# A graph-attention and LSTM kernel: narrower gathers, pipelined projections, and a cell state taken through one activation a column

## The edit

Heads: the rows are stored and gathered without the columns of ones (256 values). The vectors `a_src` and `a_dst` are folded into eight more columns of the weight and the bias, so that the projection's matmul gives the scores too. Attention: the exponentials are written straight into the message tile, in the column behind each head's 64, and the message tile has two halves. Both projecting stages are written out instead of looped; a group is normalised and transposed while the one before is multiplied, and each block is stored by itself. The input projection adds the attention's result to x in one operation a head, and reorders the gates to i, f, g, o within its loads. LSTM: the first portion is now f and i with a true sigmoid, then g, then o. The cell is no longer formed ahead of its tanh: ScalarE's activation takes tanh(i*g + f*c) with i as its scale and f*c as its bias, one column at a time, and two Identity activations behind it write the cell. h is made one column at a time. A sigmoid stands ahead of the loop, and the matmuls that fill TensorE's waiting time are 256 columns wide instead of 512.

```diff
@@ the head projection
+def wh_rows(g):
+    return g["wh"].rearrange("n d -> (n d)")[0:NP * D].rearrange("(n d) -> n d", d=D)
...
-    with sp.Fori(0, NG) as i:
-        sp.wait_ge(evac, i * GB + 2 * GB)
-        sp.dma_start(g["wh"][ds(i * GN, GN), :].rearrange("(u p) d -> p u d", p=P), wh[:, :, :, :].rearrange("p u h d -> p u (h d)")).then_inc(stored, 16)
...
+    for i in range(NG):
+        for u in range(GB):
+            b = i * GB + u
+            sp.wait_ge(evac, b + 1)
+            sp.dma_start(wh_rows(g)[b * P:(b + 1) * P, :], wh[:, u, :]).then_inc(stored[u], 16)
...
-                m = nc.tensor.matmul(ps[4 + u % 4][:, 0:D], xt[:, c, u * P:(u + 1) * P], w[:, c, :], start=c == 0, stop=c == 1)
+                m = nc.tensor.matmul(ps[4 + b % 4][:, 0:W], xt[:, i % 2, c, u * P:(u + 1) * P], w[:, c, :], start=c == 0, stop=c == 1)
             m.then_inc(whole, 1)
-        pe.wait_ge(evac, i * GB + 2 * GB)
+            if u == AHEAD and i + 1 < NG:
+                turn(i + 1)
...
+    def evacuate(i, us):
+        for u in us:
+            b = i * GB + u
+            dve.wait_ge(whole, b + 1)
+            if i > 0:
+                dve.wait_ge(stored[u], 16 * i)
+            vec.tensor_tensor(wh[:, u, :], ps[4 + b % 4][:, 0:D], bias[:, 0:D], ALU.add).then_inc(evac, 1)
+            vec.tensor_tensor(g["AS"][:, b, :], ps[4 + b % 4][:, D:W], bias[:, D:W], ALU.add).then_inc(scored, 1)
...
-            for k, a in ((0, a_src), (1, a_dst)):
-                vec.tensor_tensor(prod[:, k, :].rearrange("p (h d) -> p h d", h=HEADS), wh[:, u, :, 0:HD],
-                                  a[:, :].rearrange("p (h d) -> p h d", h=HEADS), ALU.mult).then_inc(step, 1)
-            for k in range(2):
-                dve.wait_ge(step, i * (4 * GB) + (4 * u + k + 1))
-                out = g["AS"][:, ds(i * GB + u, 1), 0:HEADS] if k == 0 else ad[:, ds(i * GB + u, 1), :]
-                vec.tensor_reduce(out.rearrange("p a h -> p (a h)"), prod[:, k, :].rearrange("p (h d) -> p h d", h=HEADS),
-                                  AX.X, ALU.add).then_inc(step, 1)
-            dve.wait_ge(step, i * (4 * GB) + 4 * (u + 1))
...
+    for r, row in enumerate(rows):
+        for k, a in enumerate((a_src, a_dst)):
+            vec.tensor_tensor(prod[:, 2 * r + k, :], row[:, 0:D], a[:, :], ALU.mult).then_inc(multiplied, 1)
...
+    for r, row in enumerate(rows):
+        for k in range(2):
+            vec.tensor_reduce(row[:, D + k * HEADS:D + (k + 1) * HEADS], heads(prod[:, 2 * r + k, :]), AX.X, ALU.add).then_inc(folded, 1)
+    dve.wait_ge(folded, 6)
+    for i in range(NG - 1):
+        normalise(i + 1, lambda k: evacuate(i, range(0, 3)))
+        evacuate(i, range(3, GB))
+    evacuate(NG - 1, range(GB))
@@ the attention aggregation
-    rows = sb("at_rows", [P, U, W])
+    rows = sb("at_rows", [P, U, D])
     pick = sb("at_pick", [P, U, P])
     pick_t = sb("at_pick_t", [P, HU, P])
-    ex = sb("at_ex", [P, 2, HU, HEADS])
     z = sb("at_z", [P, 2, HU, HEADS])
-    msg = sb("at_msg", [P, HU, W])
+    msg = sb("at_msg", [P, 2, HU, HEADS, HD + 1])
     free = sb("at_free", [1, 1])
...
-    gather_rows(pool, nc, g, g["wh"], rows, idx, staged, summed)
+    gather_rows(pool, nc, g, wh_rows(g), rows, idx, staged, summed)
...
-        nc.scalar.activation(ex[:, h, :, :], z[:, h, :, :], ACT.Exp).then_inc(exped, 1)
+        act.wait_ge(summed, i * UP + (h + 1) * HP)
+        nc.scalar.activation(msg[:, h, :, :, HD], z[:, h, :, :], ACT.Exp).then_inc(exped, 1)
...
-                    m = nc.tensor.matmul(sums[k][:, 0:W], pick[:, h * HU + u, :], msg[:, u, :], start=u == 2 * k, stop=u == 2 * k + 1)
+                    m = nc.tensor.matmul(sums[k][:, 0:W], pick[:, h * HU + u, :], msg[:, h, u, :, :].rearrange("p h d -> p (h d)"), start=u == 2 * k, stop=u == 2 * k + 1)
...
-        vec.tensor_tensor(msg[:, q * GU:(q + 1) * GU, :].rearrange("p u (h d) -> p (u h) d", h=HEADS),
-                          rows[:, h * HU + q * GU:h * HU + (q + 1) * GU, :].rearrange("p u (h d) -> p (u h) d", h=HEADS),
-                          ex[:, h, q * GU:(q + 1) * GU, :].rearrange("p u (h a) -> p (u h) a", a=1).to_broadcast([P, GU * HEADS, HD + 1]),
-                          ALU.mult).then_inc(messaged, 1)
+        m = msg[:, h, q * GU:(q + 1) * GU, :, :].rearrange("p u h d -> p (u h) d")
+        vec.tensor_tensor(m[:, :, 0:HD], rows[:, h * HU + q * GU:h * HU + (q + 1) * GU, :].rearrange("p u (h d) -> p (u h) d", h=HEADS),
+                          m[:, :, HD:HD + 1].to_broadcast([P, GU * HEADS, HD]), ALU.mult).then_inc(messaged, 1)
@@ the LSTM input projection
+        for to, of in ((0, 0), (HD, 2 * HD), (2 * HD, HD), (3 * HD, 3 * HD)):
+            sp.dma_start(gates(tile)[:, :, to:to + HD], gates(src)[:, :, of:of + HD]).then_inc(loaded, 16)
+    for i in range(NG):
+        for u in range(GB):
+            sp.wait_ge(evac, i * Q + 2 * (u + 1))
+            sp.dma_start(g["xp"][(i * GB + u) * P:(i * GB + u + 1) * P, :], out[:, u, :]).then_inc(stored[u], 16)
...
+            if i * Q + q >= 4:
+                pe.wait_ge(evac, i * Q + q - 3)
...
+            if q == AHEAD and i + 1 < NG:
+                turn(i + 1)
...
-            vec.tensor_tensor(att[:, u, :].rearrange("p (h d) -> p h d", h=HEADS),
-                              g["NUM"][:, ds(i * GB + u, 1), :].rearrange("p a (h d) -> p (a h) d", h=HEADS)[:, :, 0:HD],
-                              den[:, ds(i * GB + u, 1), :].rearrange("p a h -> p h a").to_broadcast([P, HEADS, HD]), ALU.mult).then_inc(step, 1)
-        dve.wait_ge(step, i * per + (4 + GB))
-        for u in range(GB):
-            xb = g["X"][:, ds(i * GB + u, 1), :].rearrange("p a d -> p (a d)")
-            vec.tensor_tensor(xb, xb, att[:, u, :], ALU.add).then_inc(step, 1)
...
+            for h in range(HEADS):
+                x = g["X"][:, b, h * HD:(h + 1) * HD]
+                done(vec.scalar_tensor_tensor(out=x, in0=g["NUM"][:, b, h * (HD + 1):h * (HD + 1) + HD], scalar=den[:, b, h:h + 1], in1=x,
+                                              op0=ALU.mult, op1=ALU.add))
...
+        between(2)
...
+    for i in range(NG - 1):
+        normalise(i + 1, lambda k: evacuate(i, range(2 * k, 2 * k + 2)))
+        evacuate(i, range(6, Q))
+    evacuate(NG - 1, range(Q))
@@ the LSTM
-    R = 8
+    R, WAKE, WARM = 8, 256, 24
...
-            pool.wait_ge(f_act, i * PER + (k + 1))
-            nc.gpsimd.tensor_tensor(d1[:, 2:2 * SC:SC], tf[:, :], c_now, ALU.mult).then_inc(scan_in, 1)
+            pool.wait_ge(cell_ready, i * (2 * PER) + (2 * k + 2))
+            pool.wait_ge(fi_act, i * PER + (k + 1))
+            nc.gpsimd.tensor_tensor(kept_part[:, :], fi[:, k % 2, 1, :], cell[:, :], ALU.mult).then_inc(cell_in, 1)
...
+    for n in range(WARM):
+        for j in range(4):
+            nc.tensor.matmul(g["ps"][6][32 * j:32 * j + 1, 0:WAKE], wake[:, 0:1], wake[:, :], start=True, stop=True, tile_position=(0, 32 * j))
...
-            for bank, lo in ((banks_f[s], HD), (banks_ig[s], 0), (banks_o[s], HD)):
+            for bank, lo in ((banks_fi[s], 0), (banks_g[s], HD), (banks_o[s], HD)):
...
-                nc.tensor.matmul(g["ps"][6][32 * j:32 * j + 1, :], wake[:, 0:1], wake[:, :], start=True, stop=True, tile_position=(0, 32 * j))
-            pe.wait_ge(h_ready, i * PER + (k + 1))
-            v = (k - 1) % (2 * LU)
+                nc.tensor.matmul(g["ps"][6][32 * j:32 * j + 1, 0:WAKE], wake[:, 0:1], wake[:, :], start=True, stop=True, tile_position=(0, 32 * j))
+            for c in range(2):
+                pe.wait_ge(h_ready, i * (2 * PER) + (2 * k + c + 1))
+                for r, lo in ((0, 0), (1, HD)):
+                    for j in range(4):
+                        m = nc.tensor.matmul(banks_fi[s][32 * j:32 * j + 2, 0:HD], ht[:, v, c, 1 - r:3 - r], w[:, c, j, lo:lo + HD],
+                                             start=False, stop=(r, c) == (1, 1), tile_position=(0, 32 * j))
+            m.then_inc(gates_ready, 1)
             for c in range(2):
                 for j in range(4):
-                    m = nc.tensor.matmul(banks_f[s][32 * j:32 * j + 1, 0:HD], ht[:, v, c, 1:2], w[:, c, j, HD:2 * HD],
+                    m = nc.tensor.matmul(banks_g[s][32 * j:32 * j + 1, 0:HD], ht[:, v, c, 1:2], w[:, c, j, 2 * HD:3 * HD],
                                          start=False, stop=c == 1, tile_position=(0, 32 * j))
-            m.then_inc(gates_ready, 1)
-            for r, lo in ((0, 0), (1, 2 * HD)):
-                for c in range(2):
-                    for j in range(4):
-                        m = nc.tensor.matmul(banks_ig[s][32 * j:32 * j + 2, 0:HD], ht[:, v, c, 1 - r:3 - r], w[:, c, j, lo:lo + HD],
-                                             start=False, stop=(r, c) == (1, 1), tile_position=(0, 32 * j))
             m.then_inc(gates_ready, 1)
...
+    act.wait_ge(zeroed, 4)
+    nc.scalar.activation(tc[:, :], ht[:, 0, :, 1], ACT.Sigmoid)
     with act.Fori(0, N // PER) as i:
         for k in range(PER):
```

(162 more changed lines are left out.)

142 lines of the change are left out of this document (73 added, 69 removed).

## The computation

```python
# layer 3, on h = layernorm(x)
Wh = (h @ W.T + b).reshape(N, 4, 64)
alpha_src = einsum('nhd,hd->nh', Wh, a_src);  alpha_dst = einsum('nhd,hd->nh', Wh, a_dst)
e  = leaky_relu(alpha_src[src] + alpha_dst[dst], 0.2)
ex = exp(e - segment_max(e, src)[src])
x  = x + segment_sum(ex / segment_sum(ex, src)[src] * Wh[dst], src)
# layer 4, on h = layernorm(x)
x_proj = h @ W_ih.T + b_ih + b_hh
for t in range(6250):                       # h and c start at zero
    i, f, g, o = split(x_proj[t] + h @ W_hh.T, 4)
    c = sigmoid(f) * c + sigmoid(i) * tanh(g)
    h = sigmoid(o) * tanh(c)
```

## Where the time went without the edit

| What | us |
|---|---|
| Median of three runs | 23927.46 |
| The profiled execution: its own time | 23903.88 |
| The profiled execution: its span | 23901.7 |
| Head projection: first to last matmul (L741) | 5021.5 to 5213.0 |
| Attention: first to last matmul of the messages (L980) | 7430.9 to 9667.0 |
| Input projection: first to last matmul (L1083) | 9698.8 to 10053.4 |
| LSTM: first to last write of h (L1280), 6250 of them | 10076.6 to 23736.2 |
| LSTM, within a loop body: starts of h (L1280) of two steps in a row | 18000.65, 18002.76 |
| LSTM, across the end of a loop body: the same | 18009.10, 18011.94 |
| The ScalarE table load in between (L1226), start and duration | 18009.69, 1.28 |
| Head projection: five VectorE passes a block (L762, L767 twice, L772 twice), busy | 20.8, 20.8, 20.5, 20.1, 20.0 |
| The normalisation's VectorE passes in the head projection (L82, L102), busy | 16.7, 16.4 |
| Head projection: matmuls and transposes, busy on TensorE | 56.4, 22.7 |
| Input projection: matmuls and transposes, busy on TensorE | 187.0, 22.7 |
| Input projection: granted TensorE clock, 9850 to 9900 us | 0.77 of full |
| LSTM: granted TensorE clock, 10800 to 11000 us | 1.00 of full |
| Gathers of the first graph layer (rows of 256 values): 1664, busy on GpSimd | 1580.1 |
| Idle time ahead of them, most of it issue | 515.8 |

### One profiled run, no edit

The page is one execution under the profiler, slowest core; times in us unless marked ns, Lnnn a source line. Parts: engine busy times, 40 slices in busy tenths (PEclk is TensorE's granted clock), DMA queues, the critical chain, the costliest instruction groups (busy, mean ns, idle before and its releaser), DMA issues. The chain is left out here.

```text
span 23901.7 us, 1177828 instructions
## 1 busy us (share of the span) xinstructions
PE 18780.0 (79%) x481492; PEld 14256.9 (60%) x481597; DVE 11724.7 (49%) x41911; ACT 8977.6 (38%) x40782; POOL 7768.2 (33%) x12838
## 2 busy tenths in 40 slices
PE   0000555668887777699999999999999999999998
PEld 0000333433334666377777777777777777777776
DVE  7500333357776555444444444444444444444445
ACT  0000000128884111144444444444444444444443
POOL 4776777317777777100000000000000000000000
PEclk9999777779999888799999999999999999999999
DMA  1000333200002333200000000000000000000000
GB/s 37 1 12 30 105 104 105 48 13 2 2 2 58 99 100 100 63 2 2 2 2 2 2 2 2 2 2 2 2 2 2 2 2 2 2 2 2 2 2 12
DMA packets 370442, 557.76 MB, mean 23 GB/s; under 512 B 177610, under 2 KB 254830, under 8 KB 369006
## 3 DMA queue, kind: packets, MB, share of 16 engines
q0 software_dynamic: 263728, 458.62, 7.7%
q1 hardware_dynamic: 106686, 98.81, 1.3%
HBM read 496.64 MB, written 60.32 MB: 23 GB/s over the span
## 5 line engine op out<-in xcount | busy, mean ns | idle before, releaser
L1196 PE MATMUL banks<-ls_xp,ls_sel 128*128 128x64 f32 x37500 | 5508.2, 283 | 69.5 <-DVE ls_w L1262 18.2
L1183 POOL TENSOR_TENSOR ls_d<-ls_tf,ls_cell 128x2 f32<-128x2 f32 x6250 | 1239.8, 198 | 12429.9 <-ACT ls_tf L1226 12429.9
L1196 PEld LDWEIGHTS banks<-ls_xp,ls_sel 128*128 128x128 f32 x37500 | 4654.0, 191 | 840.0 <-issue 183.8
L1211 PE MATMUL banks<-ls_w,ls_ht 128*2 128x64 f32 x200000 | 3930.7, 219 | 0.0
L471 PE MATMUL banks<-ag_rows,ag_pick 128*128 128x256 f32 x3328 | 1207.1, 526 | 3123.1 <-DMA ag_rows<-y_table,ag_idx 3093.9
L1268 DVE STREAM_TRANSPOSE ls_f_cols<-banks 128x64 f32<-128x64 f32 x6250 | 1558.9, 249 | 3331.6 <-PE banks L1205 3331.6
L1226 ACT ACTIVATE ls_tf<-ls_f_cols 128x2 f32<-128x2 f32 x6250 | 1283.7, 205 | 4917.0 <-DVE ls_f_cols L1268 4910.0
L1211 PEld LDWEIGHTS banks<-ls_w,ls_ht 128*2 128x2 f32 x200000 | 3093.1, 85 | 0.0
L471 PEld LDWEIGHTS banks<-ag_rows,ag_pick 128*128 128x128 f32 x3328 | 832.5, 262 | 3497.5 <-DMA ag_rows<-y_table,ag_idx 2490.2
L1205 PE MATMUL banks<-ls_w,ls_ht 128*1 128x64 f32 x100000 | 2519.9, 218 | 369.8 <-DVE ls_ht L1280 369.8
L1216 PE MATMUL banks<-ls_w,ls_ht 128*2 128x64 f32 x100000 | 2534.6, 219 | 0.0
(11 more groups left out here) (271 smaller groups left out, 21510.3 us busy)
## 6 DMA issues: line engine op xcount, KB each, us to landing
ag_rows<-y_table,ag_idx POOLq DMA_INDIRECT x1664, 2.7
mx_rows<-alpha_dst_table,mx_idx POOLq DMA_INDIRECT x1664, 2.3
at_rows<-wh_table,at_idx POOLq DMA_INDIRECT x1664, 2.8
projections<-xp_out SPq DMA_DIRECT2D x7, 3584.0 KB, 10.4
rec_table<-st_rec,st_idx POOLq DMA_INDIRECT x1563, 2.1
ls_xp<-projections SPq DMA_DIRECT2D x1250, 20.0 KB
rec_table<-zero POOLq DMA_DIRECT2D x5, 2496.0 KB, 17.7
rec_part<-rec_table SPq DMA_DIRECT2D x5, 2496.0 KB, 20.1
```

Source lines behind the costliest of these rows:

```text
L1196: x = nc.tensor.matmul(bank[:, 0:HD], sel[:, u, :], xp[:, b, lo:lo + HD], start=True, stop=False)
L1211: m = nc.tensor.matmul(banks_ig[s][32 * j:32 * j + 2, 0:HD], ht[:, v, c, 1 - r:3 - r], w[:, c, j, lo:lo + HD], start=False, stop=(r, c) == ...
```

## A guess before measuring

The LSTM, a serial chain of 6250 steps, was taken to bound the kernel with 13660 of 23902 us. Terms of 750, 425, 120, 110 and 75 us sum to 1480 us, giving 22450 us, range 22200 to 22850 us.

## Measured

The edit saved 0.63% of the run time.

The kernel after takes 23777.09 us, the median of four runs (23775.82 to 23788.5), against 23929.81 us before in the same session (four runs). The ratio is 0.9937 with a 95% interval of 0.9922 to 0.9953. That is faster by 153 us, a tenth of the 1480 us forecast, and outside the range of 22200 to 22850 us. The profiled execution has a span of 23775.9 us.

The account below looks back on a forecast made before the run.

Parts of the forecast that it names:

- a shorter LSTM step: LSTM step within a loop body, 2.11 us: the column's tanh starts at 1.59 instead of 1.71, 0.12 us a step, 750 us.
- table loads that leave the loop: Head of every LSTM loop body: if tanh shares the sigmoid's table, the loads go, about 0.68 us times 625, 425 us.
- the two projections: Input projection overlapped, from 355 to near 235 us, 120 less; head projection drops four of five VectorE passes, 110 less.
- the attention's gathers: Attention, paced by gathers of 1.35 us against 1.26 for 256-value rows in the first graph layer; half the difference, 75 us.
- the second column hides behind the first one's matmuls: LSTM step: the second column's work was to be hidden by the first column's matmuls, within the 0.12 us gain a step.
- the allowance made for that in the range: LSTM step: gain of 0.07 to 0.15 us, depending on what scale and bias from memory cost.
- the strongest way to end slower: LSTM: sigmoid and tanh share no table, two 1.28 us loads in every step, over 8000 us, some 31000 us; slower 0.05.

## Review

### Why the prediction was wrong

The forecast was 22450 us, with a sum of 1480 us: 750 from a shorter LSTM step, 425 from table loads that leave the loop, 120 and 110 from the two projections, 75 from the attention's gathers. Measured were 23777 us.

**The main cause.** The LSTM's step was to fall from 2.11 to 1.99 us: the cell's tanh starts 0.11 us behind o's tanh and 1.59 us behind the last h, the next h starts 0.24 us behind the tanh as before, and the second column hides behind the first one's matmuls. The tanh did start 0.11 us behind o's. What failed is what comes after its start: h came 0.41 us behind the tanh, and the second column did not hide. The forecast gave the new activation, which takes its scale and its bias from memory, the duration and the spacing of one that takes neither; the allowance made for that in the range, a gain of 0.07 instead of 0.12 us, was far too small, as the step got 0.10 us longer. The activation took 373 ns instead of 186, and the columns came 0.28 us apart. The step became 2.21 us. With both operands taken away from these tanhs alone the step was 1.97 us and the kernel took 22307 us, 1470 us less, near the forecast; with the bias alone or the scale alone it took 22824 us. The larger part is the duration of the first column's tanh: 0.187 us a step. The smaller, about 0.05 us, is the spacing: the second column's h ends 0.28 us behind the first, while the first column's matmuls take about 0.22 us, so TensorE waits for it. Together 0.237 us times 6250 is 1480 us, against the 1470 measured. The runs with one operand bear this split out: with the columns 0.19 us apart the first operand cost 517 us, and the other, which puts them 0.28 us apart, cost 953.

The Trainium skill, "ScalarE: Activation LUTs", section "What ACT_TABLE_LOAD costs", states 186 ns plus 0.833 ns an element for an activation with immediates, and about 93 ns more for each operand that is a pointer to a column. This case's runs agree: 186, 278 or 279, and 373 ns with none, one and two. With that sentence's price, 0.19 us more for the tanh, an estimate of the step is 2.18 us instead of 1.99, above the 2.11 of the old one.

**What the rewrite of the LSTM was worth.** With the old LSTM put into the kernel after and its table loaded ahead of the loop, the time was 23162 us: the new step costs 615 us over the old one. Without the scan and with the new order of the gates the cell's tanh starts 1.64 us behind the last h instead of 1.71. Its two operands from memory cost more than that: h came 0.41 us behind the start of the tanh instead of 0.24.

**The table loads** went, as the forecast made conditional on one table for sigmoid and tanh. The size is 406 us of the LSTM's time in the kernel before, against the 425 forecast, shown by that kernel with nothing but one tanh ahead of its loop: 23495 us against 23899. When the sigmoid ahead of the new loop was left out, the loads came back and cost 624 us. The path named as the strongest way to end slower, two loads in every step, did not occur: one load is left in the whole LSTM stage. The Trainium skill, "ScalarE: Activation LUTs", section "Table sets: the hidden batching unit", lists tanh in the set whose anchor is the sigmoid, and the trace agrees.

**The projections.** Forecast 120 and 110 us, measured 170 and 107 us from first to last matmul. The forecast let the input projection span 235 us, with 210 us of TensorE's busy time and 25 us beyond it. Measured were 185 us, for two reasons of about the same size. Nothing was left beyond the busy time. And the busy time itself fell from 210 to 188 us, with the granted clock at 1.00 of full instead of 0.77 and TensorE busy for 48.8 of 50 us instead of 29.9; the forecast, made with busy times at the lower clock, left that out.

**The gathers.** Forecast 75 us, measured 19. The step that failed is that rows of 256 values would bring the gather half of the way to the 951 ns of the first graph layer: its mean went from 1038 to 1026 ns. The width of the rows is not what sets the two apart: the median gather took 947 ns with rows of 260 values and 949 with 256, the same as in the first graph layer. The mean of the attention is higher because 599 of its 1664 gathers took over 1000 ns before and 540 after, and each of these runs while VectorE writes the messages or the selection matrix; none that overlaps neither took over 963 ns. That the VectorE writes hold the gathers up is read from these times and was not tested by a run.

The kernel did end faster, as forecast, but not by the forecast's route: its largest term had the wrong sign, and the others outweighed it. The outcome, 153 us faster by the medians and 126 us by the two profiled executions, adds up from the traces: 300 us from the stages ahead of the LSTM (first write of h at 9777.1 instead of 10076.6 us), 406 us from the loads, and 580 us lost in the LSTM's step (13833 us against 13254 with the old step and no loads).

### What to carry to other kernels

Price an instruction by its operands, not only by its name and shape: on this serial chain of 6250 steps two operands at 93 ns each outweighed the scan that was saved. When a change bundles several parts, look for the one that could be had alone; here one activation ahead of the loop gives 404 us and the LSTM rewrite beside it loses 615. And where a table load stands at a loop's head in the profile, make the state ahead of the loop the same as at its end.

### What the runs showed of the hardware

An activation of one column took 186 ns with immediates, 278 or 279 ns with either its scale or its bias from memory and 373 ns with both. Of two in a row the second started about 93 ns ahead of the first one's end in every case, so the spacing (0.09, 0.19, 0.28 us) grows as the duration does.

A table load takes 1283 ns, and where the next activation's input is ready, it starts within 0.02 us of the load's end (18010.89 plus 1.28 is 18012.17; the sigmoid starts at 18012.19). So it was for 624 of the 625 loads in the loop. At the head of a loop body it cost 0.64 us in the old loop and 1.0 us in the new one; in the old one it began 0.14 us ahead of the transpose that the next activation waits for, in the new one 0.01 us.

An indirect gather of 128 rows occupies GpSimd for 947 to 949 ns in the median, with rows of 260 values as with 256. It takes longer, mostly up to 1.3 us, and in the attention only where it overlaps VectorE's write of the messages or of the selection matrix. In the first graph layer some 800 gathers overlap VectorE's addition of the matmuls' sums to X, and their mean is 947 ns.
